# A convolution with the input rows as weights, its first two kernel chunks fetched during the attention, and a scores' bank freed by the exponentials that read it

**Trace summary.** The page is one execution under the profiler, slowest core; times in us unless marked ns, Lnnn a source line. Parts: engine busy times, 40 slices in busy tenths (PEclk is TensorE's granted clock), DMA queues, the critical chain, the costliest instruction groups (busy, mean ns, idle before and its releaser), DMA issues. The chain is left out here.

```text
span 2622.5 us, 48392 instructions
## 1 busy us (share of the span) xinstructions
PE 2192.9 (84%) x16587; PEld 1608.2 (61%) x16587; DVE 1693.1 (65%) x5161; ACT 1187.5 (45%) x2392; POOL 1003.7 (38%) x1262
## 2 busy tenths in 40 slices
PE   6989773999399979997799999979967888788595
PEld 4656552999266656664588788856634444665474
DVE  5778851444599977874466566656659888148563
ACT  3555511666155543221355555536645555224242
POOL 1111136333366655883133333320026565215233
PEclk8889966999599999997799999989977777568698
DMA  7000141111400000001000000000000000310213
GB/s 259 7 8 5 24 81 52 46 46 44 158 8 7 4 2 1 1 1 26 16 5 6 8 6 5 3 1 1 1 10 11 15 12 9 101 56 9 65 48 120
DMA packets 67315, 84.39 MB, mean 32 GB/s; under 512 B 9306, under 2 KB 54972, under 8 KB 66084
## 3 DMA queue, kind: packets, MB, share of 16 engines
q1 hardware_dynamic: 61480, 70.79, 9.1%
q0 software_dynamic: 5632, 10.94, 1.3%
HBM read 55.61 MB, written 26.79 MB: 31 GB/s over the span
## 5 line engine op out<-in xcount | busy, mean ns | idle before, releaser
L1638 POOL TENSOR_TENSOR L_pr<-L_pr,L_rc 128x992 f32<-128x992 f32 (+1 forms) x128 | 130.7, 1042 | 315.0 <-DVE L_rc L1692 315.0
L517 ACT ACTIVATE L_pT<-L_T 128x512 f32<-128x512 f32 x256 | 146.5, 602 | 79.1 <-PE L_T L600 76.9
L600 PEld LDWEIGHTS L_T<-sec_const,L_pr 128*128 128x128 f32 x1024 | 118.6, 148 | 99.8 <-issue 64.8
L1677 DVE TENSOR_REDUCE L_mx<-L_S 128x8 f32<-128x992 f32 (+1 forms) x128 | 82.3, 684 | 147.6 <-PE L_S L1838 147.6
L527 ACT ACTIVATE L_pr<-L_pr 128x1024 f32<-128x1024 f32 x128 | 136.7, 1068 | 81.7 <-DVE L_pr L436 76.3
L600 PE MATMUL L_T<-sec_const,L_pr 128*128 128x128 f32 x1024 | 161.0, 294 | 2.7 <-ACT L_pT L517 0.6
L590 PE MATMUL L_S<-L_kx,L_qk 32*128 32x512 f32 x512 | 151.6, 686 | 10.3 <-issue 4.1
L358 POOL TENSOR_TENSOR L_pr<-L_pr,L_mx 128x1024 f32<-128x1024 f32 x64 | 121.4, 1896 | 92.3 <-DVE L_mx L432 92.3
L612 PE MATMUL L_O<-L_pT,L_V 128*32 128x128 f32 x2048 | 144.7, 287 | 0.0
L616 PE MATMUL L_O<-L_pT,L_units 128*32 128x128 f32 x2048 | 144.6, 287 | 0.0
L351 POOL TENSOR_TENSOR L_kx<-L_qk,sec_const 128x512 f32<-128x512 f32 x64 | 66.6, 1040 | 200.5 <-ACT L_V L509 200.5
(11 more groups left out here) (574 smaller groups left out, 6265.0 us busy)
## 6 DMA issues: line engine op xcount, KB each, us to landing
conv_Tz<-kpad SPq DMA_DIRECT2D x8, 1024.0 KB, 5.6
sec_f<-in_sec_f SPq DMA_DIRECT2D x1, 6692.0 KB, 21.0
L_ctxT<-in_ctxT SPq DMA_DIRECT2D x32, 192.0 KB, 2.5
tile_in<-L0f_blank SPq DMA_DIRECT2D x1, 5200.0 KB, 30.7
L0f_xg<-tile_in SPq DMA_DIRECT2D x80, 65.0 KB, 1.8
sec_f<-in_sec_f SPq DMA_DIRECT2D x1, 4630.0 KB, 14.3
xnT<-tile_out SPq DMA_DIRECT2D x8, 512.0 KB, 6.9
xn<-tile_out SPq DMA_DIRECT2D x8, 512.0 KB, 7.6
```

The costliest lines, as they stand in the source:

```text
L517: nc.scalar.activation(pT[:, m % 2, 4 * half:4 * half + 4, :], T[:, slot(i, key, last), :].rearrange("p (j t) -> p j t", j=4), ACT.Identit ...
L600: ins = nc.tensor.transpose(T[:, slot(i, ("t", m, half), last), j * P:(j + 1) * P], pr[:, m % 4, 4 * p + h, :], C.ident)
L1638: ins = nc.gpsimd.tensor_tensor(pr[:, s % 4, :, cols], pr[:, s % 4, :, cols], rc[:, s % 2, j, :].unsqueeze(2).to_broadcast([P, 8, w]), ALU ...
L1677: nc.vector.tensor_reduce(mx[:, s % 2, j, :], S8[:, :, cols], AX.X, ALU.max).then_inc(vec.done, vec.one())
```

**Starting point.**

- median of 3 runs: 2612.99 us (2612.64 to 2617.13)
- profiled execution: time, span: 2624.23 us, 2622.5 us
- mean granted TensorE clock: 0.866
- TensorE matmuls busy: 2192.9 us (84%)
- VectorE busy: 1693.1 us (65%)
- ScalarE busy: 1187.5 us (45%)
- GpSimd busy: 1003.7 us (38%)
- first scores chosen in the top-32 attention (L2431): 1955.3 us from the start
- first fetch of the convolution issued: 2259.7 us
- last copy of the convolution starts: 2320.3 us

**Computes.**

```python
Q = (x_text @ Wq).reshape(Bb, Tt, H, DH)
K = (x_vision @ Wk).reshape(Bb, Gg, H, DH)
scores = jnp.einsum('bthd,bghd->bhtg', Q, K) / np.sqrt(DH).astype(np.float32)
scores = jnp.where(vision_mask[:, None, None, :], scores, -jnp.inf)
topv, topi = jax.lax.top_k(scores, K_TOP)          # K_TOP = 32, H = 4
probs = jax.nn.softmax(topv, axis=-1)
...
attn_mean = attn.mean(axis=1)
V = x_vision @ Wv
c_t = jnp.einsum('btg,bgd->btd', attn_mean, V)
c_t = c_t * text_mask[..., None]
x = layernorm(x_text, g_norm_in, b_norm_in)
scale_in, shift_in = jnp.split(c_t @ W_film_in + b_film_in, 2, axis=-1)
x = x * (1.0 + mod_gate * scale_in) + mod_gate * shift_in
y = s4d(x, log_dt, A_re, A_im, C_re, C_im, D_skip)

def s4d(x, ...):
    ...
    Kf = jnp.fft.rfft(K, n=n, axis=-1)
    xf = jnp.fft.rfft(x, n=n, axis=1)
    y = jnp.fft.irfft(xf * Kf.T[None], n=n, axis=1)[:, :L]
    return y + x * D_skip
```

**Patch.** In the attention the two first kernel chunks are fetched at its start, into two weight tiles that are not used any more. The bank of scores is given back by its own semaphore once the four exponentials of the scores are done, ahead of the four of the left-over copy. TensorE forms the scores of the next block right after the averaging, and the next group's transposes, query and key projections and value projection each take place one step earlier, as do the ScalarE operations that feed and empty them. In the convolution the 32 columns of the rows are the weights and the 128 columns of the channel's Toeplitz matrix stream; four channels write four strips of 32 partitions of one bank. VectorE copies each bank to SBUF, TensorE transposes it, and ScalarE writes it to `y`. The other six chunks are fetched during the convolution, the third of the ring into a tile of its own.

```diff
--- before.py
+++ after.py
@@ -2240,7 +2240,7 @@
 TAKEN = -3e38
 
 
-def attention_top32(nc, C, x3, w96, xr, rs, nm):
+def attention_top32(nc, C, x3, w96, xr, rs, nm, kernels):
 
 
 
@@ -2285,6 +2285,7 @@
         q_ready, k_ready, v_ready = a.sem("q_ready"), a.sem("k_ready"), a.sem("v_ready")
         neg_ready, spread, scored = a.sem("neg_ready"), a.sem("spread"), a.sem("scored")
         chosen, exped, kept, summed = a.sem("chosen"), a.sem("exped"), a.sem("kept"), a.sem("summed")
+        scores_read = a.sem("scores_read")
         inverted, shared, weighted = a.sem("inverted"), a.sem("shared"), a.sem("weighted")
         averaged, aT_ready, ct_done, ctT_ready = a.sem("averaged"), a.sem("aT_ready"), a.sem("ct_done"), a.sem("ctT_ready")
         film_done, film_ready = a.sem("film_done"), a.sem("film_ready")
@@ -2298,6 +2299,8 @@
 
         @block.sync
         def _(sp):
+            for c in range(2):
+                fetch_kernels(nc, sp, C, kernels[c], c)
             for g in range(GROUPS):
                 if g >= 2:
                     sp.wait_ge(v_made, done(g - 2))
@@ -2474,7 +2477,7 @@
 
         @block.scalar
         def _(act):
-            for x in (xnT_ready, q_ready, k_ready, v_ready, exped, aT_ready, ctT_ready, film_ready, xr_ready):
+            for x in (xnT_ready, q_ready, k_ready, v_ready, exped, aT_ready, ctT_ready, film_ready, xr_ready, scores_read):
                 act.sem_inc(x, CREDIT)
 
             def rows_in(g):
@@ -2516,7 +2519,7 @@
                         src = Wk[:, n % 2, h, :] if j else S[:, n % 2, h * P:(h + 1) * P]
                         ins = nc.scalar.activation(x[:, n % 2, h, :], src, ACT.Exp, bias=nmax[:, n % 2, h:h + 1],
                                                    accum_out=sums[:, n % 2, j, h:h + 1])
-                ins.then_inc(exped, 1)
+                    ins.then_inc(exped if j else scores_read, 1)
 
             def rows_again(g):
                 act.wait_ge(affine_ready, 3)
@@ -2555,6 +2558,7 @@
             take(0)
             keep_qk(0)
             keep_v(0)
+            rows_in(1)
             for s in range(NB + 6):
                 g, k = divmod(s, GRP)
                 if 1 <= s < NB + 1:
@@ -2567,13 +2571,13 @@
                     keep_film(s - 4)
                 if g + 1 < GROUPS:
                     if k == 0:
-                        rows_in(g + 1)
+                        take(g + 1)
                     if k == 1:
-                        take(g + 1)
+                        keep_qk(g + 1)
                     if k == 2:
-                        keep_qk(g + 1)
-                    if k == 3:
                         keep_v(g + 1)
+                if k == 3 and g + 2 < GROUPS:
+                    rows_in(g + 2)
                 if k == 3 and g < GROUPS:
                     rows_again(g)
                 if k == 1 and g >= 2:
@@ -2610,7 +2614,7 @@
                 pe.wait_ge(q_ready, done(g))
                 pe.wait_ge(neg_ready, g + 1)
                 pe.wait_ge(spread, done(n))
-                pe.wait_ge(exped, done(n - 2))
+                pe.wait_ge(scores_read, done(n - 2))
                 out = S[:, n % 2, :].rearrange("p (h t) -> p h t", h=H3)
                 nc.tensor.matmul(out, C.ones[0:1, :],
                                  neg[0:1, g % 2, k * P:(k + 1) * P].unsqueeze(1).to_broadcast([1, H3, P]),
@@ -2655,19 +2659,19 @@
                 g, k = divmod(s, GRP)
                 if 2 <= s < NB + 2:
                     average(s - 2)
+                if s + 1 < NB:
+                    score(s + 1)
                 if 3 <= s < NB + 3:
                     gather(s - 3)
                 if 4 <= s < NB + 4:
                     make_film(s - 4)
                 if g + 1 < GROUPS:
+                    if k == 0:
+                        turn(g + 1)
                     if k == 1:
-                        turn(g + 1)
+                        project_qk(g + 1)
                     if k == 2:
-                        project_qk(g + 1)
-                    if k == 3:
                         project_v(g + 1)
-                if s + 1 < NB:
-                    score(s + 1)
                 if k == 1 and g >= 2:
                     reverse(g - 2)
 
@@ -2679,58 +2683,74 @@
 RING = 3
 
 
-def convolve(nc, C, xr, y):
-
+def convolve(nc, C, xr, y, first_two):
 
 
 
     with ExitStack() as ctx:
         a = Alloc(nc, ctx, "conv")
-        Tz = a.sb("Tz", [P, RING, CD, P])
+        third = a.sb("third", [P, CD, P])
+        kernels = (*first_two, third[:, :, :])
+        z = a.sb("z", [P, 2, 512])
+        Z = a.ps("Z", [P, 2, 512])
         Y = a.ps("Y", [P, 2, 512])
-        fetched = [a.sem(f"fetched{k}") for k in range(RING)]
-        summed, y_a, y_v = a.sem("summed"), a.sem("y_a"), a.sem("y_v")
+        summed, z_ready, turned, y_ready = a.sem("summed"), a.sem("z_ready"), a.sem("turned"), a.sem("y_ready")
         xr3 = xr[:, :].rearrange("p (b d) -> p b d", b=NB)
         y3 = y[:, :].rearrange("p (b d) -> p d b", b=NB)
-        kpad = C.kpad_dram
         block = ctx.enter_context(nc.Block())
 
         @block.sync
         def _(sp):
-            for c in range(CHUNKS):
+            for c in range(2, CHUNKS):
                 if c >= RING:
                     sp.wait_ge(summed, c - RING + 1)
-
-                src = bass.AP(tensor=kpad.tensor, offset=kpad.offset + c * CD * 2 * P,
-                              ap=[[1, P], [2 * P, CD], [1, P]])
-                sp.dma_start(Tz[:, c % RING, :, :], src).then_inc(fetched[c % RING], 16)
+                fetch_kernels(nc, sp, C, kernels[c % RING], c)
 
         @block.tensor
         def _(pe):
+            def turn(c):
+                pe.wait_ge(z_ready, c + 1)
+                if c >= 2:
+                    pe.wait_ge(y_ready, c - 1)
+                for i in range(4):
+                    ins = nc.tensor.transpose(Y[:, c % 2, i * P:(i + 1) * P], z[:, c % 2, i * P:(i + 1) * P], C.ident)
+                ins.then_inc(turned, 1)
+
             for c in range(CHUNKS):
-                pe.wait_ge(fetched[c % RING], 16 * (c // RING + 1))
+                pe.wait_ge(C.kernels_in[c % RING], 16 * (c // RING + 1))
                 if c >= 2:
-                    pe.wait_ge(y_v if c % 2 else y_a, c // 2)
-                for d in range(CD):
-                    ins = nc.tensor.matmul(Y[:, c % 2, d * NB:(d + 1) * NB], Tz[:, c % RING, d, :],
-                                           xr3[:, :, c * CD + d], start=True, stop=True)
+                    pe.wait_ge(z_ready, c - 1)
+                for i in range(4):
+                    for j in range(4):
+                        d = 4 * i + j
+                        ins = nc.tensor.matmul(Z[NB * j:NB * j + NB, c % 2, i * P:(i + 1) * P], xr3[:, :, c * CD + d],
+                                               kernels[c % RING][:, d, :], start=True, stop=True)
                 ins.then_inc(summed, 1)
+                if c:
+                    turn(c - 1)
+            turn(CHUNKS - 1)
+
+        @block.vector
+        def _(v):
+            for c in range(CHUNKS):
+                v.wait_ge(summed, c + 1)
+                if c >= 2:
+                    v.wait_ge(turned, c - 1)
+                nc.vector.tensor_copy(z[:, c % 2, :], Z[:, c % 2, :]).then_inc(z_ready, 1)
 
         @block.scalar
         def _(act):
-            for c in range(0, CHUNKS, 2):
-                act.wait_ge(summed, c + 1)
-                nc.scalar.activation(y3[:, c * CD:(c + 1) * CD, :], Y[:, 0, :].rearrange("p (d b) -> p d b", d=CD),
-                                     ACT.Identity).then_inc(y_a, 1)
-
-        @block.vector
-        def _(v):
-            for c in range(1, CHUNKS, 2):
-                v.wait_ge(summed, c + 1)
-                nc.vector.tensor_copy(y3[:, c * CD:(c + 1) * CD, :],
-                                      Y[:, 1, :].rearrange("p (d b) -> p d b", d=CD)).then_inc(y_v, 1)
-
-
+            for c in range(CHUNKS):
+                act.wait_ge(turned, c + 1)
+                nc.scalar.activation(y3[:, c * CD:(c + 1) * CD, :], Y[:, c % 2, :].rearrange("p (d b) -> p d b", d=CD),
+                                     ACT.Identity).then_inc(y_ready, 1)
+
+
+def fetch_kernels(nc, sp, C, place, c):
+
+    kpad = C.kpad_dram
+    src = bass.AP(tensor=kpad.tensor, offset=kpad.offset + c * CD * 2 * P, ap=[[1, P], [2 * P, CD], [1, P]])
+    sp.dma_start(place, src).then_inc(C.kernels_in[c % RING], 16)
 
 
 def film_feed_forward(nc, C, x3, y, spare, rs0, nm0, tg):
@@ -3554,6 +3574,7 @@
         rest_landed = ctx.enter_context(nc.semaphore("rest_landed"))
         C.last_landed = ctx.enter_context(nc.semaphore("last_landed"))
         C.late_landed = ctx.enter_context(nc.semaphore("late_landed"))
+        C.kernels_in = [ctx.enter_context(nc.semaphore(f"kernels_in{k}")) for k in range(RING)]
         C.v_ipa_dram = nc.dram_tensor("v_ipa", (P, INNER), F32, kind="Internal").ap()
```

(5 more changed lines are left out.)

**Effect.** The edit saved 1.2% of the run time.

| | before | after |
|---|---|---|
| median | 2613.82 us (2612.64 to 2617.13) | 2581.77 us (2578.16 to 2591.42) |
| ratio, 95% interval | | 0.9881 (0.9853 to 0.991) |
| span of the profiled execution | 2622.5 us | 2576.4 us |
| attention: first MAX8 to the end of the last negated maximum | 280.5 us | 280.4 us |
| convolution: first fetch in its block to the first transfer of the next stage | 62.3 us | 28.7 us |

The kernel is 32 us faster, not 61. The two profiled executions differ by 46 us, but about 11 us of that had appeared before the middle of the program, in stages that the change doesn't touch: a transfer that both kernels issue long ahead of the change started at 1203.8 us before and 1192.8 us after, with a granted clock of 0.86 and 0.91 in the first 400 us. So stages are compared here by their own lengths.

The account below looks back on a forecast made before the run. The prediction took VectorE to set the attention's pace and TensorE's 128-column weight loads the convolution's, with fetches the convolution's limit afterwards. It summed 2613 - 27 (attention) - 34 (convolution) = 2552 us, range 2538 to 2578.

Parts of the forecast that it names:

- The convolution, forecast at 28 us for 62: Convolution: overlapping four-strip passes at 0.055 us make a chunk 3.5 us against 6.8; stage 28 us for 62, minus 34.
- The rest of the sum: Convolution: fetches become the limit, six of 1 MB about 22 us with waits, plus some 6 us for the last chunk.
- The attention, forecast at 27 us back of 31: Attention: scores right behind the averaging, earlier bank release and projections take back 27 of VectorE's 31 us waiting for scores.
- The bank's early release: Attention: freeing the scores' bank after four exponentials, not eight, is one reason for the 27 us; no size of its own.
- The rival that the prediction named: Strips do not overlap, convolution 74 us; a wait on GpSimd's weights takes back the attention's gain: 2625 us; slower 0.03.
- The side effect that was expected to be free: Attention's start: the two early fetches delay the context's load, but the norm's statistics cover that; no cost counted.

**Why the prediction was right about the convolution and wrong about the attention.**

**The main cause of the measured outcome.** The kernel got 32 us faster because the convolution fell from 62.3 to 28.7 us, by 33.6 us. With the new convolution alone and the attention as before the kernel took 2582.19 us (2616.0 us for the kernel before beside it), against 2581.77 us for the whole change. The other part, which reorders the attention, gave nothing: its stage took 280.5 us before and 280.4 us after. Behind this stand a gain of about 12.7 us from its other parts and a loss of 12.6 us from the place of the scores in TensorE's queue; that the two are equal is chance.

**The convolution, forecast at 28 us for 62: right, 28.7 us.** The prediction reckoned that the weight loads of 128 columns, 0.213 us a pass at half clock, filled TensorE there, and that products with 32-column weights in four strips overlap, by a pattern elsewhere in the same kernel: four passes in 0.11 us at high clock, so 0.055 us each at half. Measured are 0.053 us: 1.70 us at half clock from the start of one chunk's 32 passes to the next's. That is 0.213 / 0.053 = 4.0 times the pace of the form before, which loaded 128 columns of weights for 32 that stream. The Trainium skill, "TensorE: Matmul & The Clock Gate", Part 3, says that packed column tiles compute side by side, with a measured speedup of 2.38 for three of them; the trace agrees that they do, with four strips at the 4.0 above.

The rest of the sum came out right partly by luck. It had the fetches as the limit, with 22 us for six and 6 us behind the last. TensorE waited for the last chunk until 24.3 us after the first fetch of the stage and 4.4 us remained, so two errors of about 2 us cancelled. The fetches are the limit only in part: TensorE waits 6.6 us for them and is busy 20.2 of 28.7 us, and they moved 220 GB/s, not the 346 of the forecast. Each chunk's transposes were four passes instead of eight. Of the 33.6 us some 5.8 are the first chunk's fetch, which now runs during the attention; the rest is left to the narrow weights. That split is read from the traces, and no run separates the two.

**The attention, forecast at 27 us back of 31: this step failed.** The prediction reckoned that VectorE sets the pace, that it waits 31 us for scores which stand too far back in TensorE's queue, and that scores put first would end those waits at no cost. The waits did fall, from 38.2 to 13.9 us including the 7.4 us at the start. But VectorE's time in the stage is still the same, piece by piece: waits for scores and sums and the negated maxima were 38.3 + 0.3 + 8.2 = 46.8 us before and are 14.2 + 13.0 + 18.2 = 45.4 us after.

What the step left out is what stands behind the scores. TensorE may write them only when ScalarE has done the exponentials of the block two back; with the scores in front it stands there in 28 of 32 steps, 37.9 us, and holds up the gather and the FiLM product behind them. ScalarE, which does the copies of these ahead of the next exponentials, waits for the gather 57.2 us. Each queue in turn waits for the other, a ring of 8.4 us in the step that was read and 280.4 / 32 = 8.8 us a block over the stage, against the 7.6 us that VectorE needs to choose. Moving that one line back to the end of the step, with the rest of the change kept, brought the two waits to 2.0 and 1.0 us and the stage to 267.8 us. So the order of the scores costs 12.6 us in the stage (two executions of the same attention code differed by 2.8 us), and takes back all that the rest of the change gives there. Leaving out the product that adds the masks to the scores, half of TensorE's work on them and inside the ring, shortened the stage by 19.0 us to 261.4 us in one run, which agrees with a ring that sets the pace.

**The size, apart from the order.** Even with the scores last in the step, as before the change, the attention gains 12.7 us and not 27. The bank's early release, which the prediction counted among its reasons, showed no gain in the one run that had it alone (280.5 us): before the change TensorE waited only 6.5 us for the exponentials. By difference the 12.7 us come from the earlier projections, or from both together; the projections alone were not run. With the scores last, 24.7 us of VectorE's waits for scores remain, 7.3 of them the start. Of the other 17 us, 14.1 are five waits of 2.8 us, one in a group of four blocks, where TensorE writes the scores behind the next group's transposes and at the lower clock (granted 0.50), in 4.1 instead of 2.2 us. What would remove them stays open: with the scores between FiLM and the projections the stage is as long (267.7 us), and ScalarE then waits for the projections (23.3 and 19.0 us).

**The rival that the prediction named did not come.** It had strips that do not overlap, at 0.213 us a pass, and 0.053 us was measured; and it had a new wait for GpSimd's weights ahead of the scores. TensorE's wait for them fell from 48.1 to 16.5 us in the stage. Another suspect was GpSimd in VectorE's way, as VectorE's negated maxima took 18.2 us after the change and 8.2 before. It is a consequence of the order: with the scores last they took 7.6 us. With GpSimd spreading the keys earlier, and the scores left in front, they took 4.5 us less, the waits for sums 5.8 us more, and the stage 280.1 us.

**The side effect that was expected to be free** looks free: the two early fetches delay the context's transfers (median 5.1 us from issue to landing, 3.1 before), and the first choice of scores still came 23.5 us after the statistics began (1944.3 - 1920.8), as it did before (1955.3 - 1931.8).

**What to carry to other kernels.**

An operation may go forward in an in-order queue only if what it waits for comes forward as well; otherwise everything behind it inherits the wait. Before such a move, write down for one step what the moved operation waits for, what then stands behind it, and whether the engine it waits for needs any of that first: if so, the sum around the ring can be the new pace, and it has to be compared with the pace of the engine that was to gain. Waits of one engine that vanish are no gain until the stage is shorter; and where weight loads fill TensorE, it is worth working out the form with the narrow operand as the weights, in strips side by side: here a chunk's extra transposes cost 1.1 us at half clock, and its products fell from 6.8 to 1.7 us.

**What the runs showed of the hardware.**

The negated maximum, a VectorE operation on 128x4 elements in SBUF that takes 0.17 us in the median of the kernel before, took 1.00 us when it started while a GpSimd operation was running. VectorE, then GpSimd, in the kernel after:

```profile
2001.93 1.00 DVE L2441 TENSOR_SCALAR L_nmax<-L_top 128x4 f32<-128x4 f32 x1
2002.85 0.17 DVE L2447 RECIPROCAL L_rcp<-L_total 128x4 f32<-128x4 f32 x1
```

```profile
2001.87 1.04 POOL L2339 TENSOR_TENSOR L_kx<-L_kT,sec_const 128x512 f32<-128x512 f32 x1
```

It ended with the GpSimd operation, 2002.93 against 2002.91 us. So it was in all 20 of the stage's 32 maxima that took over 0.2 us: each started during a GpSimd operation on two tensors and ended 0.02 to 0.03 us behind it, the longest after 1.23 us. They add up to 18.2 us, against 8.2 before. The reciprocals were not lengthened: 18 of them started within 0.1 us of the start of a 1.04 us GpSimd operation and still took 0.18 us. The Trainium skill, "SBUF — State Buffer", section "Who interferes with whom", says that VectorE in a two-port mode and GpSimd share a port pair that the first to issue holds for its whole instruction; the trace agrees with that for this operation, though no run here shows which mode it used.
